# A four-layer transformer kernel whose plan of steps is split by engine and given new positions

### Which function is being tuned?

```python
# layer 0: RMS norm with a conditioned scale, 8 query heads on 1 key head, rotary, gated MLP
h = ada_rms(x, t, ln1_w, ln1_tw)
x = x + softmax(rope(h @ Wq.T) @ rope(h @ Wk.T).T / 8) @ (h @ Wv.T) @ Wo.T
h = ada_rms(x, t, ln2_w, ln2_tw)
x = x + silu(h @ Wg.T) * (h @ Wu.T) @ Wd.T
# layer 1: layer norm with scale, shift and gate; 16 heads with normalised q and k and a bias; MLP with gelu
x = x + attn(_ln(x) * (scale1 + 1.0) + shift1) * gamma1
h = _gelu_tanh((_ln(x) * (scale2 + 1.0) + shift2) @ Wfc1.T + bfc1)
x = x + (h @ Wfc2.T + bfc2) * gamma2
# layer 2: masked attention, 16 query heads on 4 key heads that come from a latent of 128 channels
x = x + masked_attn(...) @ Wo.T
# layer 3: 8 experts of 64 channels (64 -> 256 -> 64), a conditioned layer norm and an output projection
h = gelu(einsum("btel,elf->btef", xr, W1) + b1)
y = einsum("btef,efl->btel", h, W2) + b2
x = x + silu(_layernorm(y) * (1 + scale) + shift) @ out_W + out_b
```

### What does the change do?

Steps that held the work of several engines are split into one step for each part. Every step has an integer position of its own, read from a list for its name in the order in which the steps are made, in place of positions computed from a few decimals. The lists of positions are all new. The weights' schedule counts only the steps that head a group (those not in FOLLOWS). The arithmetic instructions of each step are the same as before, and each goes to the same engine.

```diff
 PLACE = {
-    "up": [20.454, 37.767, 53.191, 68.795, 84.763, 103.542, 123.675, 150.32],
-    "a norm": [5.129, 20.284, 36.786, 52.257, 68.508, 84.489, 101.725, 116.045, 131.58, 149.683, 163.613],
-    "a stats": [0.371, 0.058, 1.254, 1.305, 1.385, 1.775, 1.491, 2.771],
...
+    "scores": [43, 50, 68, 86, 108, 134, 161, 192, 204, 220, 250, 279, 328, 353, 409, 435, 484, 508, 561, 593, 651,
...
+    "softmax": [44, 45, 47, 54, 55, 51, 52, 53, 62, 63, 56, 57, 61, 72, 74, 64, 65, 71, 82, 83, 73, 75, 80, 90, 92, 84,
...
+    "up": [293, 294, 295, 296, 297, 298, 299, 300, 301, 302, 303, 304, 305, 306, 307, 308, 309, 310, 311, 312, 372,
...
-    def at(self, pos, fn, *args):
-        self.work.append((pos, len(self.work), fn, args))
+        self.places = {name: iter(at) for name, at in PLACE.items()}
+
+    def at(self, name, fn, *args):
+        self.work.append((next(self.places[name]), len(self.work), fn, args))
+
+    def over(self, name, gen, pieces):
+
+        for _ in range(pieces):
+            self.at(name, next, gen, None)
...
-    def unit(self, g):
-        a = g + AHEAD
-        if a < UNITS and a % 2 == 0:
-            self.banks = [self.dp.take() for _ in range(4)]
-            self.add("scores", a, self.banks)
-        if g % 2 == 0 and g > 1:
-            self.banked("values", g - 2)
-        if 0 <= g + 1 < UNITS:
-            self.add("normalise", g + 1)
...
+    def softmax(self, g):
+        us, s, nm = self.banks[pair(g)], self.ss.take(), self.nm.take()
...
+        self.add("max", g, us, s, nm)
...
+        yield
+        self.add("exp", g, us, s, nm)
...
+        yield
+        self.add("norm", g)
+        yield
+        us = [self.dp.take() for _ in range(keys(g) * HEADS[layer(g)] // 512)]
+        self.add("turn", g, us)
+        for k, u in enumerate(us):
+            yield
+            self.add("copy", g, k, u)
+            self.dp.give(u)
...
     def up(self, q, c, j):
         us = [self.dp.take() for _ in range(2 if q < 4 else 1)]
+        self.add("up", q, c, j, us)
+        yield
         f = self.f.take()
-        self.add("up", q, c, j, us, f)
+        self.add("act", q, c, j, us[0], f)
+        self.dp.give(us[0])
+        yield
+        if q < 4:
+            self.add("gate", q, c, j, us[1], f)
+            self.dp.give(us[1])
+            yield
+        self.add("ghi", q, c, j, f)
+        yield
+        self.add("glo", q, c, j, f)
         self.f.give(f)
-        self.dp.give(*us)
...
+FOLLOWS = frozenset(("nsqr", "nrs", "nhi", "nlo", "raw", "kvraw", "rot", "unp", "unw", "unm", "kdc", "vc", "adc", "adf",
+                     "exp", "copy", "cx", "cxl", "oadd", "act", "gate", "ghi", "glo", "dadd", "gelu", "y", "ladd"))
...
-        for s, step in enumerate(steps):
+        for s, step in numbered(steps):
```

More of the change, by code:

```diff
@@ L31 @@
 PLACE = {
[6 rows of a table removed]
[L38 to L58, removed]
[4 rows of a table removed]
-    "last step": [0.705, 0.71],
@@ L64 @@
-    "a stats": [0.371, 0.058, 1.254, 1.305, 1.385, 1.775, 1.491, 2.771],
[L65 to L72, removed]
+    "once": [2, 0, 40, 125, 843, 909, 1214, 2226, 5, 89, 322, 400, 436, 511, 572, 614, 678, 734, 809, 848],
@@ new lines @@
+    "final": [16, 17, 18, 19, 20, 21, 22, 23, 24, 25, 26, 27, 28, 137, 138, 139, 140, 141, 142, 148, 149, 150, 151,
[17 rows of a table added]
+    "trig": [1, 3, 4, 29, 81, 96, 104, 133, 288, 323, 344, 404, 586, 626, 659, 703],
+    "xb": [1129, 1497, 1856, 2467, 1680, 2025, 2427, 2957],
+    "out": [239, 240, 241, 242, 243, 244, 245, 246, 547, 548, 549, 550, 553, 554, 555, 556, 878, 879, 880, 881, 882,
[36 rows of a table added]
+    "down": [319, 320, 335, 337, 345, 346, 363, 364, 405, 406, 418, 419, 428, 429, 446, 448, 474, 482, 483, 485, 494,
[13 rows of a table added]
@@ new lines @@
+    "first": [2706, 2708, 2711, 2712, 2725, 2726, 2731, 2733, 2741, 2743, 2745, 2746, 2751, 2752, 2756, 2757, 3288,
[4 rows of a table added]
+    "second": [2721, 2727, 2729, 2740, 2742, 2744, 2753, 2754, 2755, 2771, 2776, 2777, 3294, 3295, 3296, 3307, 3308,
+        3309, 3316, 3319, 3321, 3338, 3339, 3340, 3456, 3458, 3459, 3464, 3468, 3469, 3486, 3487, 3488, 3492, 3493,
+        3494, 3608, 3609, 3610, 3615, 3616, 3617, 3622, 3623, 3624, 3628, 3630, 3632, 3637, 3638, 3639, 3650, 3651,
+        3653, 3662, 3663, 3664, 3670, 3671, 3672],
@@ L73 @@
+    "last": [2875, 2876, 2888, 2889, 2898, 2899, 2903, 2904, 3432, 3425, 3433, 3434, 3442, 3443, 3461, 3467, 3552,
+        3553, 3564, 3565, 3572, 3573, 3580, 3581, 3697, 3699, 3702, 3704, 3711, 3713, 3714, 3715, 3716, 3717, 3718,
+        3719, 3720, 3721, 3722, 3723],
 }
@@ L325, in __init__ @@
         self.dp, self.f, self.nm, self.ss = dp, f, nm, ss
-        self.work, self.steps, self.raw_values = [], [], {}
-    def at(self, pos, fn, *args):
-        self.work.append((pos, len(self.work), fn, args))
[L331 to L335, removed]
+        self.work, self.steps, self.raw_values, self.banks = [], [], {}, {}
+        self.places = {name: iter(at) for name, at in PLACE.items()}
[4 more added lines that the diff above has]
+            self.at(name, next, gen, None)
     def add(self, *step):
         self.steps.append(step)
[L340 to L344, removed]
     def stats(self, i):
@@ L354, in stats @@
             yield
[L355 to L360, removed]
+        for half in (0, 1):
+            if centred(i):
+                self.add("nsub", i, half, u)
+                if half:
+                    self.dp.give(u)
+                yield
+            self.add("nsqr", i, half)
+            yield
         for half in (0, 1):
@@ L363, in stats @@
             yield
-        self.banked("nvar", i)
+        u = self.dp.take()
+        self.add("nvar", i, u)
         yield
+        self.add("nrs", i, u)
+        self.dp.give(u)
     def final(self, i):
@@ L369, in final @@
         self.add("nbc", i, u)
+        yield
         fs = []
         for c in range(4):
-            if len(fs) == 2:
-                self.f.give(fs.pop(0))
             fs.append(self.f.take())
-            self.add("nfin", i, c, fs[-1], u)
-            if c < 3:
+            self.add("nfin", i, c, fs[c], u)
+            if c == 3:
+                self.dp.give(u)
+            yield
+            self.add("nhi", i, c, fs[c])
+            yield
+            for z in {0: (), 1: (0,), 2: (1,), 3: (2, 3)}[c]:
+                self.add("nlo", i, z)
+                self.f.give(fs[z])
                 yield
-        self.dp.give(u)
-        self.f.give(*fs)
-        yield
     def projected(self, what, L, n, t):
@@ L384, in projected @@
         if what == "k" and L == 2:
-            self.banked("kd", n)
+            u = self.dp.take()
+            self.add("kd", n, u)
             yield
+            self.add("kdc", n, u)
+            self.dp.give(u)
+            yield
+        u = self.dp.take()
+        self.add("un1" if L == 1 else "kv" if what == "k" and L == 0 else "ro1", k, u)
+        yield
         f = self.f.take()
@@ L389, in projected @@
             g = self.f.take()
-            self.banked("un1", k, f, g)
+            self.add("raw", k, f, g, u)
+            self.dp.give(u)
             yield
-            self.banked("un2", k, g)
+            u = self.dp.take()
+            self.add("un2", k, g, u)
             yield
-            self.banked("un3", k, f, g)
+            self.add("unp", k, u)
+            self.dp.give(u)
+            yield
+            self.add("unw", k, g)
+            yield
+            u = self.dp.take()
+            self.add("un3", k, g, u)
+            yield
+            self.add("unm", k, f, u)
+            self.dp.give(u)
             self.f.give(g)
+            yield
         else:
@@ L398, in projected @@
                 self.raw_values[n] = self.f.take()
-                self.banked("kv", k, f, self.raw_values[n])
+                self.add("kvraw", k, f, self.raw_values[n], u)
             else:
-                self.banked("ro1", k, f)
+                self.add("raw", k, f, u)
+            self.dp.give(u)
             yield
-            g = self.f.take()
+            u = None
             if swapped_by_dma(L, n, t):
+                g = self.f.take()
                 self.add("swap", k, f, g)
                 yield
-                self.add("ro2", k, f, g, None)
-            elif L == 2:
-                self.add("ro2", k, f, g, None)
-            else:
-                self.banked("ro2", k, f, g)
+            elif L == 0:
+                u = self.dp.take()
+                self.add("rot", k, f, u)
+                yield
+                g = self.f.take()
+            else:
+                g = self.f.take()
+            self.add("ro2", k, f, g, u)
+            if u is not None:
+                self.dp.give(u)
             self.f.give(g)
+            yield
         if what == "q":
@@ L422, in projected @@
             self.f.give(f)
-            yield
     def value(self, L, n, t, half=0):
-        self.banked("v", L, n, t, half)
```

(256 more changed lines are left out.)

143 lines of the change are left out of this document (65 added, 78 removed), and 195 rows, old and new, of the table PLACE.

### What does the profiler show before the change?

How to read it: one execution, slowest core, us unless ns; L and a number is a source line. 1 busy time by engine, 2 the same in 40 slices (tenths; PEclk the granted TensorE clock), 3 DMA queues, 4 the chain that set the end, 5 groups by cost and what they waited for, 6 DMA issues and landing times.

```text
span 2042.0 us, 35192 instructions
## 1 busy us (share of the span) xinstructions
PE 1886.0 (92%) x12840; PEld 1502.3 (74%) x12840; DVE 1139.8 (56%) x3224; ACT 1029.7 (50%) x2474; POOL 804.5 (39%) x1094
## 2 busy tenths in 40 slices
PE   5789999999999999999899989989999989977887
PEld 3568777888888878888778877768876778755565
DVE  5757434644553456444765686575564685465453
ACT  3543322532343444543565465466567566367765
POOL 4556562211113334233677454237332442243320
PEclk8889999999999999999999999999999989978988
DMA  7335676556445444435444533442534334322311
GB/s 242 106 132 172 241 255 243 190 207 214 154 152 196 165 157 151 167 126 200 152 164 157 206 118 136 140 150 83 187 114 145 140 117 168 135 78 70 122 63 52
DMA packets 98651, 314.76 MB, mean 154 GB/s; under 512 B 11568, under 2 KB 13232, under 8 KB 96944
## 3 DMA queue, kind: packets, MB, share of 16 engines
q1 hardware_dynamic: 98480, 312.52, 44.3%
HBM read 242.48 MB, written 66.58 MB: 151 GB/s over the span
## 4 chain that ended last, share of the span: by engine, by line
PE 68%; DVE 11%; POOL 7%; ACT 6%; issue 4%; DMA 3%; SPq 0%; POOLq 0%; DVEq 0%; ACTq 0%
PE B L195 62%; PE B L198 5%; DVE FB L216 2%; DMA ST<-in_wpack 2%; ACT SS L201 2%; POOL W L213 2%; POOL SS L210 2%; POOL FB L213 2%; DVE T L213 1%; DVE SS L219 1%; POOL R L213 1%; ACT FB L201 1%; POOL W L210 1%; ACT GF L201 1%; DVE PT L207 1%
## 5 line engine op out<-in xcount | busy, mean ns | idle before, releaser
L210 POOL TENSOR_SCALAR SS<-SS,NM 128x256 f32<-128x256 f32 (+1 forms) x640 | 288.0, 467 | 744.1 <-DVE NM L225 744.0
L195 PE MATMUL B<-HM,W 128*128 128x512 f32 x2304 | 536.2, 392 | 10.6 <-DVE HM L216 4.9
L195 PEld LDWEIGHTS B<-HM,W 128*128 128x128 f32 x2304 | 432.0, 189 | 106.9 <-DVE HM L216 7.7
L195 PE MATMUL B<-G,W 128*128 128x512 f32 x1536 | 392.5, 405 | 13.7 <-POOL W L213 7.1
L195 PEld LDWEIGHTS B<-G,W 128*128 128x128 f32 x1536 | 287.1, 193 | 77.4 <-POOL W L213 8.0
L201 ACT ACTIVATE SS<-SS,NM 128x256 f32<-128x256 f32 (+1 forms) x512 | 240.5, 471 | 131.0 <-DVE NM L219 130.4
L195 PE MATMUL B<-HA,W 128*128 128x512 f32 x864 | 225.9, 411 | 10.1 <-DVE HA L213 3.8
L195 PEld LDWEIGHTS B<-HA,W 128*128 128x128 f32 x864 | 164.8, 197 | 50.8 <-issue 8.2
L198 PE MATMUL B<-ident,SS 128*128 128x128 f32 x1152 | 174.5, 289 | 23.2 <-POOL SS L210 22.7
L198 PEld LDWEIGHTS B<-ident,SS 128*128 128x128 f32 x1152 | 134.1, 146 | 68.3 <-issue 39.1
L213 DVE TENSOR_TENSOR G<-FB,G 128x512 fp32r<-128x512 f32 x128 | 101.1, 791 | 140.4 <-ACT G L201 140.3
(11 more groups left out here) (111 smaller groups left out, 2732.2 us busy)
## 6 DMA issues: line engine op xcount, KB each, us to landing
W<-kept SPq DMA_DIRECT2D x357, 512.0 KB, 4.3
kept<-W SPq DMA_DIRECT2D x119, 512.0 KB, 4.6
ST<-in_wpack SPq DMA_DIRECT2D x139, 256.0 KB, 2.9
Y<-in_adaw SPq DMA_DIRECT2D x12, 1024.0 KB, 7.2
FB<-FB SPq DMA_DIRECT2D x52, 64.0 KB, 3.3
X<-in_xT SPq DMA_DIRECT2D x1, 3072.0 KB, 13.3
out_xT<-X SPq DMA_DIRECT2D x12, 256.0 KB, 2.2
FB<-in_pos SPq DMA_DIRECT2D x4, 256.0 KB, 5.4
```

What stands on the lines that cost most here:

```text
L195: return self.real.matmul(*a, **k) if self.real is not None else self
L210: return self.real.tensor_scalar(*a, **k) if self.real is not None else self
```

### How long did it take before?

| what | value |
|---|---|
| time, median of 3 runs | 2040.47 us (2034.48 to 2043.46) |
| span of the profiled execution | 2042.0 us |
| TensorE matmul busy | 1886.0 us, 92%, 12840 instructions |
| VectorE busy | 1139.8 us, 56%, 3224 instructions |
| ScalarE busy | 1029.7 us, 50%, 2474 instructions |
| GpSimd busy | 804.5 us, 39%, 1094 instructions |

### What was predicted before the run?

TensorE was taken to bound the kernel, with only its waits able to shrink: 27 us from the four largest and a few us from the rest, 30 us in all, 2040 - 30 = 2010 us, range 1978 to 2040 us.

### Did it help?

Run time went down by 2.9%.

The changed kernel takes 1982.82 us (median of 4 runs, 1980.78 to 1986.5) beside 2037.89 us for the kernel before: a ratio of 0.9713, with a 95% interval of 0.9685 to 0.974 (the two medians alone divide to 0.9730, inside it). It is faster by 55 us.

What follows compares the result with a forecast made beforehand.

Steps and rivals of the forecast that it cites:

- The stretch from 400 to 600 us: TensorE from 400 to 600 us: busy 199.42 of 200 us, so nothing to be won there.
- The way to the other side: ScalarE's exponentials and MLP activations alternate differently: 20 more table loads, half showing on TensorE, about 2053 us; slower 0.11.
- The term of the four largest waits: TensorE's waits for T, SS, PT and R, 79.9 us: about 68 us reachable, some 40% or 27 us won.
- The term of the many short waits: TensorE's other 76 us of idle time, spread over many short waits: a few us won.
- the matmuls stay where they are: TensorE's matmuls, busy 1886.0 us: no arithmetic added or removed, so only waits can shrink.
- Refinement, not a new overlap: Positions of up, out and norms lie near the old ones at coarse scale: some 40% of 68 us expected.

Runs made afterwards that it cites:

- the slowest mixture: TensorE's steps in the changed kernel's new order, the other engines' in the old order as far as allowed; 2139.27 us, ratio 1.0481 to the kernel before.

### Why was the prediction right in direction and wrong in size?

The change made the kernel faster, 1982.82 us beside 2037.89 us (ratio 0.9713, 0.9685 to 0.974). The forecast was 2010 us, a gain of 30 us; the time lies in its range of 1978 to 2040 us, but the gain was 55 us, nearly twice as large.

**The main cause.** The parts of a step (exponential, rounding, remainder, copy, eviction) stand at positions of their own in a new order of steps, so that VectorE stops less in its queue at a part whose input is not there while other work stands behind it. With the new order of steps kept, TensorE's order exactly as in the changed kernel, and only each part put back directly behind its step, the kernel took 2041.03 us, a ratio of 1.0011 to the kernel before: the whole gain was gone. The split with the old order gave 1.0011 too. So neither the split nor the new order of steps shortens the kernel without the parts' own positions; what own positions do in the old order of steps was not measured. The traces divide the gain by time. Up to 900 us TensorE did 5202 matmuls before, 5372 with the new order of steps and each part behind its step, and 5391 after the change; from 900 to 1979 us it did 7270, 7175 and 7451. So the new order of steps brings the lead of the first 900 us, and the own positions keep it and bring the rest. The runs do not separate two effects of such a position: the place in the queue, and the moment at which the part hands its PSUM bank to the next product in the list.

The trace shows the first of them: before, VectorE stood 2.34 us in front of a remainder whose rounding ScalarE had not done, with a reciprocal and a maximum behind it; after, those start 1.7 us earlier; with each part put back behind its step the 2.34 us are there again. (The Trainium skill, page "Trainium Architecture — The Big Picture", section "Inside one NeuronCore", says that each engine runs its own instruction stream and meets the others only through semaphores; the trace agrees, since those 2.34 us on VectorE end with ScalarE's result.) This place belongs to the attention's parts, which bring the smaller share of the gain; for the other parts, and for ScalarE's queue, no single place is shown.

**What held.** TensorE's waits bound the kernel, and the work was unchanged: VectorE was busy 1139.8 us before and 1142.5 us after. The stretch from 400 to 600 us, said to have nothing to win, gained 0.6 us. The way to the other side, 20 more table loads on ScalarE, did not come: 4 more, 5 us of its time.

**The term of the four largest waits was a little too large.** For the norm statistics T, the scaled weights SS, the transposed copies PT and the rstd R together 27 us were forecast, 40% of 68 us. They fell from 79.9 to 59.9 us, by 20.0 us, and T not at all (27.6 to 30.7 us). The 68 us left out the wait ahead of the first matmul, which grew from 11.7 to 14.3 us; without it they fell by 22.6 us.

**The term of the many short waits was the first miss.** It stood at "a few us". The rest of TensorE's idle time fell from 76.1 to 53.1 us, by 23 us. The wait for split weights from GpSimd, for example, went from 7.1 to 0.4 us (3.0 us with the new order of steps and each part behind its step). In that kernel the four large waits were already down to 63.2 us, but the others stood at 86.8 us: it was the short waits that the parts' own positions shortened. The step that failed was to take a wait's size as the measure of what a new order can do for it: 76 us in short waits gave as much as 80 us in four large ones.

**The matmul time was the second miss.** It was taken as fixed, since "the matmuls stay where they are", so its term was 0. It fell from 1886.0 to 1866.0 us, 20.0 us of the 63 us between the two profiled executions. The granted clock shows why: 0.963 before, 0.972 after. From 300 to 325 us the kernel before had 3.7 us of idle time and a granted clock of 0.93, a mean between the two levels of 1.2 and 2.4 GHz; the changed kernel had no idle time there and 1.00. Over nine profiled executions of this program in different orders, busy time times clock stays between 1809 and 1821 us while busy time goes from 1866 to 1934 us: what changes in the matmul time is the clock, not the work. (The Trainium skill, page "TensorE: Matmul & The Clock Gate", section "What's actually happening", says that the array's clock is gated by how busy it has lately been, at half or full rate; the traces agree in that the kernels with less idle time had the higher mean clock at either end, 0.972 with 113.0 us idle and 0.940 with 210.1 us; in between they need not follow, 0.961 with 139.2 us and 0.966 with 150.0 us.) With it, 43.0 us less idle time gave 63 us.

**"Refinement, not a new overlap" was half true.** The steps did keep nearly their order: between the kernels 77 of TensorE's 1054 steps, 78 of ScalarE's and some 200 of VectorE's lie off the order that both share. But the conclusion that a small rearrangement is worth little failed: that is worth 55 us.

**Where the gain sits.** With positions of their own for the attention's parts alone the ratio was 0.9936, for all other parts alone 0.9855, and for both 0.9713. Against 1.0011 with none that is 0.75%, 1.56% and 2.98%, so some 14 us come only with both (9 us by the medians). Which single move brings how much stays open. Combining TensorE's new order with the others' old one took 2139.27 us (1.0481), the reverse 2097.53 us (1.0284): in this kernel an order of one engine has no worth of its own apart from the others'.

### What carries over to other kernels?

When several in-order queues work off one plan, give each engine's part of a step its own place, and look for places where an engine waits for its own step's earlier part while ready work stands behind it. Count the short waits of the bounding engine as well as the long ones, and add the matmul time that comes back with the granted clock: here 20 us with 43 us of idle time. Orders of engines have to be changed together: here moving TensorE's alone, or the others' alone, cost 3 to 5%.

### What was not expected of the hardware?

The price of idle time on TensorE beyond the idle time itself: from the changed kernel to the slowest mixture, idle time grew by 97.1 us (113.0 to 210.1) and matmul busy time by 68.1 us (1866.0 to 1934.1) for the same 12840 matmuls, while the mean granted clock fell from 0.972 to 0.940. Between before and after it was 20.0 us for 43.0 us. It is no fixed rate: freeing the attention's parts alone lowered idle time from 150.0 to 139.2 us with the busy time at 1884.9 and 1887.6 us.
